# Attention block for 128 sequences: x, k and q turned by a crossbar DMA instead of by TensorE, with a new order of the work on every engine

### What is the reference?

```python
xn = layer_norm(x, norm_g, norm_b)
q = softmax((xn @ Wq + bq).reshape(B, T, H, dh), axis=-1)   # over the 32 features of a head
k = softmax((xn @ Wk + bk).reshape(B, T, H, dh), axis=1)    # over the tokens
v = (xn @ Wv + bv).reshape(B, T, H, dh)
ctx = einsum('bnhd,bnhl->bhdl', k, v)
y = einsum('bnhd,bhdl->bnhl', q, ctx).reshape(B, T, D)
scale, shift = split(silu(cond) @ emb_W + emb_b, 2)
h = layer_norm(y, sn_g, sn_b) * (1 + scale) + shift
out = x + cond * (silu(h) @ out_W + out_b)
```

### What does the change do?

x, k and q are no longer turned by TensorE. ScalarE writes the fp16 high half and VectorE the low half side by side into one tile (x16, k16, q16), in the layout in which the value stands, now from SBUF and not from a PSUM bank; SyncE issues one transposing DMA of that tile (128 x 1024 fp16, 256 KB) to xT, kT or qT. y is still turned by TensorE. k is projected for one sequence at a time, 128 columns to a matmul, into one bank. x is loaded twice: into xin for the norm, and later into xres for the residual sum. The copy of a sequence's row of factors into `tab` on VectorE is gone; ScalarE and VectorE read `tabs` itself. The loop has no separate order for the drain. The order of steps in slot n (the number is the sequence's offset):

| engine | before | after |
|---|---|---|
| PE | turn k -2, k/2, turn q -2, turn y -3, k/2, ctx -2, v, out -4, turn x +2, y -2, q | v, turn y -3, q, k, y -2, ctx -1, out -3 |
| ACT | k high -2, q high -2, u and tanh -3, ctx high -2, exp q -1, exp k, silu high -3, v high, x high +2, yhat -2 | x high +2, v high, q high -1, exp k, exp q, k high, yhat -2, u and tanh -2, ctx high -1, silu high -2 |
| DVE | q and max -1, k low -2, x stats +2, q low -2, table -3, ctx -2, k max, xhat +2, q sums -1, silu -3, v, y stats -2, k sums -1, x low +2, y -2, out -4 | k sums -2, y -3, x stats +3, k low -1, v, q sums -1, ctx -2, silu -3, q and max, out -4, k max, q low -1, xhat +3, y stats -2, x low +2 |
| POOL | mask -2, q - max -1, x rsqrt +2, ctx low -2, q -1, silu low -3, v low, y rsqrt -2, gate -4, sum -4 | mask -2, x rsqrt +3, q -1, ctx low -2, silu low -3, q - max, gate -5, y rsqrt -2, sum -6, v low |
| SP | gate -2, x +4, store -4 | x again -5, turn x +1, turn q -1, gate -3, turn k, x +7, store -7 |

```diff
--- before
+++ after
...
-UNROLL = 8
+NEK, NXT, NV = 3, 4, 4
+        yhat = over(embw, 4 * D, [2, D])
-        ek = sb("ek", [P, 2, KC, 2 * P])
-        xin = sb("xin", [P, 8, D])
+        q16 = sb("q16", [P, 2, 2, D], F16)
+        qT = sb("qT", [P, 2, 2 * KC, P], F16)
+        ek = sb("ek", [P, NEK, KC, P])
+        k16 = sb("k16", [P, 2, 2, D], F16)
+        kT = sb("kT", [P, 2, 2 * KC, P], F16)
+        xin = sb("xin", [P, 4, D])
+        xres = sb("xres", [P, 4, D])
-        xT_hi = sb("xT_hi", [P, 2, KC, 2 * P], F16)
-        xT_lo = sb("xT_lo", [P, 2, KC, 2 * P], F16)
+        x16 = sb("x16", [P, 2, 2, D], F16)
+        xT = sb("xT", [P, NXT, 2 * KC, P], F16)
-        k_hi = sb("k_hi", [P, 2, D], F16)
-        k_lo = sb("k_lo", [P, 2, D], F16)
-        qT_hi = sb("qT_hi", [P, 2, KC, P], F16)
-        qT_lo = sb("qT_lo", [P, 2, KC, P], F16)
-        ps_xT = bank("ps_xT")
-        ps_kc = bank("ps_kc")
+        ps_c = bank("ps_c")
-        ps_qy = bank("ps_qy")
+        ps_y = bank("ps_y")
...
+                for b in each(n + 1):
+                    sp.wait_ge(xl_rdy, b + 1)
+                    if b >= NXT:
+                        sp.wait_ge(k_ps, b - NXT + 1)
+                        sp.wait_ge(v_ps, b - NXT + 1)
+                        sp.wait_ge(q_ps, b - NXT + 1)
+                    sp.dma_start_transpose(xT[:, b % NXT, :, :], x16[:, b % 2, :, :].rearrange("p l d -> p (l d)")).then_inc(xT_in[b % 2], 16)
+                for b in each(n - 1):
+                    sp.wait_ge(ql_rdy, b + 1)
+                    if b >= 2:
+                        sp.wait_ge(y_ps, b - 1)
+                    sp.dma_start_transpose(qT[:, b % 2, :, :], q16[:, b % 2, :, :].rearrange("p l d -> p (l d)")).then_inc(qT_in[b % 2], 16)
...
+                for b in each(n):
+                    sp.wait_ge(kl_rdy, b + 1)
+                    if b >= 2:
+                        sp.wait_ge(ctx_ps, b - 1)
+                    sp.dma_start_transpose(kT[:, b % 2, :, :], k16[:, b % 2, :, :].rearrange("p l d -> p (l d)")).then_inc(kT_in[b % 2], 16)
+                for b in each(n + 7):
+                    if b >= 4:
+                        sp.wait_ge(xhat_rdy, b - 3)
+                    sp.dma_start(xin[:, b % 4, :], x[b]).then_inc(x_in[b % 4], 16)
...
-                        mm = pe.transpose(ps_kc[:, d, :], ek[:, pp, d, h * P:(h + 1) * P], ident[:, :])
-                        mm = pe.transpose(ps_qy[:, d, :], qn[:, p2, d * HC:(d + 1) * HC, :], ident[:, :])
-                        mm = pe.transpose(ps_xT[:, c, :], xhat[:, r % 2, c * P:(c + 1) * P], ident[:, :])
...
+                for b in each(n):
+                    token_proj(b, "v", ps_v, v32_rdy, v_ps)
...
+                for b in each(n):
+                    token_proj(b, "q", ps_q, q32_rdy, q_ps)
+                for b in each(n):
+                    weights(b, "k")
+                    pe.wait_ge(xT_in[b % 2], 16 * (b // 2 + 1))
+                    if b >= 1:
+                        pe.wait_ge(ek_rdy, b)
+                    xt = xT[:, b % NXT, :, :]
                     for d in range(KC):
                         f = slice(d * P, (d + 1) * P)
-                        mm = three(ps_kc[:, d, :], [(k_hi[:, p2, f], k_lo[:, p2, f], v_hi[:, v4, f], v_lo[:, v4, f])])
+                        mm = three(ps_k[:, d, :], [(w_hi["k"][:, c, f], w_lo["k"][:, c, f], xt[:, c, :], xt[:, KC + c, :])
+                                                   for c in range(KC)])
...
+                for b in each(n - 2):
+                    pe.wait_ge(qT_in[b % 2], 16 * (b // 2 + 1))
+                    pe.wait_ge(cl_rdy, b + 1)
+                    if b >= 1:
+                        pe.wait_ge(yhat_rdy, b)
+                    for d in range(KC):
+                        mm = three(ps_y[:, d, :], [(qT[:, b % 2, d, :], qT[:, b % 2, KC + d, :], c_hi[:, b % 2, d, :], c_lo[:, b % 2, d, :])])
+                    mm.then_inc(y_ps, 1)
+                for b in each(n - 1):
+                    pe.wait_ge(kT_in[b % 2], 16 * (b // 2 + 1))
+                    pe.wait_ge(vl_rdy, b + 1)
+                    if b >= 1:
+                        pe.wait_ge(ctx_rdy, b)
+                    for d in range(KC):
+                        f = slice(d * P, (d + 1) * P)
+                        mm = three(ps_c[:, d, :], [(kT[:, b % 2, d, :], kT[:, b % 2, KC + d, :], v_hi[:, b % NV, f], v_lo[:, b % NV, f])])
                     mm.then_inc(ctx_ps, 1)
...
+                for b in each(n + 2):
+                    act.wait_ge(xhat_rdy, b + 1)
+                    if b >= 2:
+                        act.wait_ge(xT_in[b % 2], 16 * (b // 2))
+                    nc.scalar.activation(x16[:, b % 2, 0, :], xhat[:, b % 2, :], ACT.Copy).then_inc(xh_rdy, 1)
...
+                for b in each(n - 1):
+                    act.wait_ge(qn_rdy, b + 1)
+                    if b >= 2:
+                        act.wait_ge(qT_in[b % 2], 16 * (b // 2))
+                    nc.scalar.activation(q16[:, b % 2, 0, :], qn[:, b % 2, :, :], ACT.Copy, scale=P_SCALE).then_inc(qh_rdy, 1)
...
+                for b in each(n):
+                    act.wait_ge(ek_rdy, b + 1)
+                    if b >= 2:
+                        act.wait_ge(kT_in[b % 2], 16 * (b // 2))
+                    nc.scalar.activation(k16[:, b % 2, 0, :], ek[:, b % NEK, :, :], ACT.Copy, scale=P_SCALE).then_inc(kh_rdy, 1)
...
+                for b in each(n - 1):
+                    dve.wait_ge(kh_rdy, b + 1)
+                    stt(k16[:, b % 2, 1, :].rearrange("p (c t) -> p c t", t=P), ek[:, b % NEK, :, :], P_SCALE,
+                        k16[:, b % 2, 0, :].rearrange("p (c t) -> p c t", t=P), ALU.mult, ALU.subtract).then_inc(kl_rdy, 1)
...
+                for b in each(n - 1):
+                    dve.wait_ge(qh_rdy, b + 1)
+                    stt(q16[:, b % 2, 1, :].rearrange("p (h d) -> p h d", d=DH), qn[:, b % 2, :, :], P_SCALE,
+                        q16[:, b % 2, 0, :].rearrange("p (h d) -> p h d", d=DH), ALU.mult, ALU.subtract).then_inc(ql_rdy, 1)
...
+                for b in each(n + 2):
+                    dve.wait_ge(xh_rdy, b + 1)
+                    tt(x16[:, b % 2, 1, :], xhat[:, b % 2, :], x16[:, b % 2, 0, :], ALU.subtract).then_inc(xl_rdy, 1)
...
```

More of the change, by code:

```diff
@@ L183, in cond_attention @@
         o_fac_rdy, oscale_rdy, ohi_rdy, osplit_rdy = (sem(k) for k in ("o_fac_rdy", "oscale_rdy", "ohi_rdy", "osplit_rdy"))
-        x_in = [sem(f"x_in{r}") for r in range(8)]
+        x_in = [sem(f"x_in{r}") for r in range(4)]
+        xres_in = [sem(f"xres_in{r}") for r in range(4)]
         gate_in = [sem(f"gate_in{r}") for r in range(4)]
@@ L195, in cond_attention, with each, slots @@
         q_ps, q32_rdy, qmx_rdy, qd_rdy, qe_rdy, qsum_rdy, rq_rdy, qn_rdy = (sem(k) for k in ("q_ps", "q32_rdy", "qmx_rdy", "qd_rdy", "qe_rdy", "qsum_rdy", "rq_rdy", "qn_rdy"))
-        qT_ps, qTh_rdy, qTl_rdy = (sem(k) for k in ("qT_ps", "qTh_rdy", "qTl_rdy"))
+        qh_rdy, ql_rdy = (sem(k) for k in ("qh_rdy", "ql_rdy"))
         y_ps, yst_rdy, ymv_rdy, yve_rdy, yrs_rdy, ynm_rdy, yhat_rdy = (sem(k) for k in ("y_ps", "yst_rdy", "ymv_rdy", "yve_rdy", "yrs_rdy", "ynm_rdy", "yhat_rdy"))
-        yT_ps, tab_rdy, u_rdy, th_rdy, s_rdy, sh_rdy, sl_rdy = (sem(k) for k in ("yT_ps", "tab_rdy", "u_rdy", "th_rdy", "s_rdy", "sh_rdy", "sl_rdy"))
+        yT_ps, u_rdy, th_rdy, s_rdy, sh_rdy, sl_rdy = (sem(k) for k in ("yT_ps", "u_rdy", "th_rdy", "s_rdy", "sh_rdy", "sl_rdy"))
         o_ps, o1_rdy, o2_rdy, o3_rdy = (sem(k) for k in ("o_ps", "o1_rdy", "o2_rdy", "o3_rdy"))
         block = ctx.enter_context(nc.Block())
[L205 to L232, removed]
+        FIRST, LAST = -10, B + 10
+        def each(b):
+            return (b,) if 0 <= b < B else ()
+        def slots(one, before):
+            for n in range(FIRST, LAST):
                 if n in before:
                     before[n]()
[L235 to L239, removed]
+                one(n)
         KEYS = "kvq"
-        def pair_half(r, lag):
-            return ((r - lag) // 2) % 2, (r - lag) % 2
         @block.sync
@@ L266, in load_rest, with one @@
                 load_w("o", out_W)
[L268 to L271, removed]
+            def one(n):
+                for b in each(n - 5):
+                    if b >= 4:
+                        sp.wait_ge(o3_rdy, b - 3)
+                    else:
+                        sp.wait_ge(wsum_rdy, 2)
+                    sp.dma_start(xres[:, b % 4, :], x[b]).then_inc(xres_in[b % 4], 16)
+                for b in each(n + 1):
[10 more added lines that the diff above has]
+                    sp.dma_start_transpose(qT[:, b % 2, :, :], q16[:, b % 2, :, :].rearrange("p l d -> p (l d)")).then_inc(qT_in[b % 2], 16)
+                for b in each(n - 3):
+                    if b >= 4:
                         sp.wait_ge(o2_rdy, b - 3)
@@ L274, in one @@
                         sp.wait_ge(emb_ps, 2)
[L275 to L282, removed]
```

(136 more changed lines are left out.)

405 lines of the change are left out of this document (140 added, 265 removed).

### Where does the old version spend its time?

How to read it: one execution, slowest core, us unless ns; L and a number is a source line. 1 busy time by engine, 2 the same in 40 slices (tenths; PEclk the granted TensorE clock), 3 DMA queues, 4 the chain that set the end, 5 groups by cost and what they waited for, 6 DMA issues and landing times.

```text
span 1805.2 us, 38058 instructions
## 1 busy us (share of the span) xinstructions
PE 1756.6 (97%) x12917; PEld 1174.9 (65%) x12917; DVE 1369.6 (76%) x3129; ACT 1136.4 (63%) x2725; POOL 1335.4 (74%) x1302
## 2 busy tenths in 40 slices
PE   7599999999999999999999999999999999999996
PEld 5366666666666666666666666666666666666663
DVE  5577777777777777777877777777777777777775
ACT  4366666666666666666666666666666666666664
POOL 0467777777777777777777777777777777777777
PEclk9899999999999999999999999999999999999999
DMA  5011121121221121211221211211211211212211
GB/s 198 30 36 54 54 71 54 54 71 53 55 70 54 57 68 53 63 62 54 64 61 53 71 54 53 71 54 54 71 54 54 71 53 54 70 54 58 66 42 53
DMA packets 58806, 110.46 MB, mean 61 GB/s; under 512 B 6364, under 2 KB 6392, under 8 KB 58616
## 3 DMA queue, kind: packets, MB, share of 16 engines
q1 hardware_dynamic: 58560, 108.03, 19.6%
q10 hardware_dynamic: 56, 0.01, 0.0%
HBM read 74.46 MB, written 33.55 MB: 60 GB/s over the span
## 4 chain that ended last, share of the span: by engine, by line
PE 91%; issue 3%; POOL 2%; DVE 2%; ACT 1%; DMA 0%; POOLq 0%; ACTq 0%; DVEq 0%
PE ps_k L298 18%; PE ps_q L298 18%; PE ps_o L298 18%; PE ps_v L298 17%; PE ps_qy L298 5%; PE ps_kc L298 5%; PE ps_xT L433 3%; PE ps_qy L403 3%; PE ps_kc L394 3%; PE ps_yT L412 3%; POOL w_o L891 0%; ACT w_v L529 0%; POOL v_lo L882 0%; POOL w_lo_o L851 0%; POOL qn L876 0%
## 5 line engine op out<-in xcount | busy, mean ns | idle before, releaser
L529 ACT ACTIVATE w_v<-ps_yT,tab 128x128 f32<-128x128 f32 x512 | 192.5, 456 | 151.7 <-DVE tab L733 151.7
L871 POOL TENSOR_TENSOR c_lo<-w_k,c_hi 128x512 f16<-128x512 f32 x128 | 148.4, 1160 | 187.1 <-ACT c_hi L543 187.1
L298 PE MATMUL ps_k<-xT_lo,w_hi_k 128*128 128x256 f16 x1024 | 279.1, 273 | 0.0
L298 PE MATMUL ps_k<-xT_hi,w_lo_k 128*128 128x256 f16 x1024 | 279.1, 273 | 0.0
L298 PE MATMUL ps_k<-xT_hi,w_hi_k 128*128 128x256 f16 x1024 | 279.1, 273 | 0.0
L582 ACT ACTIVATE yhat<-ps_qy,ynm,yrs 128x512 f32<-128x512 f32 x128 | 99.5, 778 | 275.8 <-DVE ynm L797 275.8
L891 POOL TENSOR_TENSOR w_o<-w_o,embw 128x512 f32<-128x512 f32 x128 | 162.8, 1272 | 118.0 <-DVE w_o L802 118.0
L558 ACT ACTIVATE ek<-ps_k,knb,qk_fac 128x128 f32<-128x128 f32 x512 | 224.8, 445 | 7.6 <-DVE knb L751 7.6
L776 DVE BATCH_NORM_STATS2 yst<-ps_qy 128x6 f32<-128x512 f32 x128 | 89.5, 699 | 171.6 <-PE ps_qy L298 171.6
L876 POOL TENSOR_TENSOR qn<-qe,rq 128x512 f32<-128x512 f32 x128 | 173.2, 1353 | 49.1 <-DVE rq L762 49.1
L298 PE MATMUL ps_o<-w_hi_o,s_hi 128*128 128x512 f16 x512 | 194.1, 379 | 3.3 <-POOL s_lo L879 3.3
(11 more groups left out here) (150 smaller groups left out, 4930.6 us busy)
## 6 DMA issues: line engine op xcount, KB each, us to landing
xin<-in_x_dram SPq DMA_DIRECT2D x128, 256.0 KB, 2.9
embw<-in_cond_dram SPq DMA_DIRECT2D x128, 256.0 KB, 4.0
out_dram<-w_q SPq DMA_DIRECT2D x128, 256.0 KB, 3.2
embw<-in_L_cond_emb_W_dram SPq DMA_DIRECT2D x1, 2048.0 KB, 15.8
w_k<-in_L_cond_Wk_dram SPq DMA_DIRECT2D x4, 256.0 KB, 4.3
w_v<-in_L_cond_Wv_dram SPq DMA_DIRECT2D x1, 1024.0 KB, 7.3
w_q<-in_L_cond_Wq_dram SPq DMA_DIRECT2D x1, 1024.0 KB, 9.5
w_o<-in_L_cond_out_W_dram SPq DMA_DIRECT2D x1, 1024.0 KB, 17.8
```

Of the source, the lines that this page charges most:

```text
L298: mm = pe.matmul(out_ap, lhsT, rhs, start=(at == 0), stop=(at == total - 1))
L529: u = nc.scalar.activation(u32[:, p3, c, :], ps_yT[:, c, :], ACT.Identity, bias=tab[:, (r - 3) % 4, T_B + c:T_B + c + 1], scale=tab[:, (r ...
L871: tt(c_lo[:, p0, :, :], ctx32[:, p0, :, :], c_hi[:, p0, :, :], ALU.subtract).then_inc(cl_rdy, 1)
```

### What were the times without the change?

| | before |
|---|---|
| time, median of 3 runs | 1805.55 us (1804.7 to 1807.1) |
| the profiled execution: its own time, and its span | 1806.97 us, 1805.2 us |
| mean granted TensorE clock | 0.994 of full speed |
| busy: PE, DVE, POOL, ACT | 1756.6 (97%), 1369.6 (76%), 1335.4 (74%), 1136.4 us (63%) |
| chain that ended last, by engine | PE 91%, issue 3%, POOL 2%, DVE 2%, ACT 1% |
| DMA: moved, mean rate, share of the 16 engines in the main queue | 110.46 MB, 61 GB/s, 19.6% |
| longest waits of PE | 27.2 us for xhat, in 5 waits; 4.6 us for the low half of k, in 2 |

### What was predicted before the run?

The prediction took TensorE to bound the kernel, before at 13.47 us a sequence and after at about 12.2. Its sum was 1805 - 160 + 20 = 1665 us, taken as 1660, range 1628 to 1790.

### What happened to the run time?

Run time went up by 1.2%.

The kernel after takes 1827.69 us (median of 4 runs, 1826.35 to 1828.36) against 1806.22 us before: a ratio of 1.0119, 95% interval 1.0101 to 1.0136. It is slower by about 21 us, and about 168 us slower than the 1660 us forecast. The profiled execution took 1828.36 us, with a span of 1826.6 us.

A forecast was written before the change was run, and what follows sets the result against it.

The forecast's parts named there:

- TensorE loses three groups of transposes, k's projection costs 0.1 us more, and a slot would be 12.2 us: On TensorE: 1.32 us of transposes go, k's projection becomes 2.68 us; about 12.2 us a sequence, 160 us less in all.
- VectorE and GpSimd lose little and stay at 10.4 and 10.3 us a slot: VectorE and GpSimd keep their work of 10.4 and 10.3 us a sequence, 85% of TensorE's 12.2, so TensorE stays the limit.
- Slips of 0.1 us a sequence at handovers with 1 us of slack: At several handovers between engines with about 1 us of slack: slips of about 0.1 us a sequence, 15 us in all.
- The layout by hand: Engines' work laid out in the new order: each fits, with about 1 us slack at y's variance rsqrt and GpSimd's low halves.
- 5 us more in fill and drain: At the kernel's start and end: 5 us added, part of the 20 us set against the 160 us gain.
- The strongest way to slower: crossbar DMAs that land after 10 us: Transposing DMAs landing only after 10 us make 14 us a sequence, about 1875 us; slower overall was given 0.23.

### Why was the prediction wrong?

The change was forecast to take 1660 us (its own sum gave 1665), and it took 1827.69 us against 1806.22 us before. **Main cause: in the new order VectorE operations that take two tensors from SBUF start beside GpSimd operations on 512 elements and are held until these end, 2.6 us a slot, so that VectorE needs 12.9 us of a 13.6 us slot where it needed 10.4 us, and GpSimd, working in order, stands still 2.2 us a slot for the variance of y that VectorE then delivers late.** With y's statistics alone moved ahead of the held operation the kernel took 1763.78 us. With the two GpSimd operations behind which VectorE was held most cut to one element (so that their other 511 elements are left out), and nothing else changed, it took 1651.17 us: TensorE, the DMAs and the rest of the change do not stand in the way. TensorE's busy time did fall, from 1756.6 to 1626.9 us, but it stood idle 1.2 us a slot for the normalized y, which needs that variance.

Names used below: ynm is minus the mean of y times the inverse root of its variance, on one element a partition; km and knb are the two steps to the shift of k's softmax, on four elements; the silu product and xhat (the normalized x) have 512. All run on VectorE. The gate product and the residual sum are GpSimd's last two operations on the output, with 512 elements.

- *TensorE loses three groups of transposes, k's projection costs 0.1 us more, and a slot would be 12.2 us.* Right. One group of transposes is left, k's 48 matmuls took 2.68 us against 2.62 us before, and with the two GpSimd operations cut short the slot was 12.2 us with TensorE busy all the time.
- *VectorE and GpSimd lose little and stay at 10.4 and 10.3 us a slot.* This is the step that failed: VectorE needed 12.9 us and GpSimd 11.0 us. The durations were taken from a trace in which each operation stood in its place: before, ynm and knb ran while GpSimd was idle (0.17 us each). In the new order knb runs behind the start of the gate product and ynm behind that of the residual sum, and they took 1.16 and 1.20 us; with km and the silu product the four grew by 2.6 us. GpSimd is held in turn: its inverse root of y's variance went from 0.55 to 0.92 us and its mask product from 1.04 to 1.45 us, beside the low halves of x and k that VectorE now takes from SBUF. Reductions were not held: q's maximum, over 512 elements in SBUF, took 0.69 us in both kernels. The Trainium skill, page "SBUF — State Buffer", section "Who interferes with whom", says that a VectorE instruction with two SBUF inputs contends with a GpSimd instruction that reads SBUF, that copy, cast and tensor_scalar can too in their two-port modes, and that the one to issue first keeps the shared port to its end. The traces agree for GpSimd's operations on 512 elements: ynm and knb end with the one beside them, and xhat, where it starts beside one, shortly behind it (1.2 to 1.5 us); they take 0.16 and 0.54 us when none runs. They do not for GpSimd's inverse root on one element: with y's statistics moved, knb started beside it and took 0.16 us.
- *Slips of 0.1 us a sequence at handovers with 1 us of slack.* Missed by more than ten times: the slot of 13.6 us is 1.4 us above TensorE's 12.2. The layout by hand had named the right place, the inverse root (rsqrt) of y's variance on GpSimd, but put y's statistics on VectorE at once behind knb, the low half of q and xhat, all taken as short. With these statistics moved to before km and knb the kernel took 64 us less, and GpSimd's wait for the variance was gone. But VectorE was then held at xhat and the low half of x, which took 1.5 and 1.6 us instead of 0.5 and 0.7 us, both on the chain that ended last.
- *5 us more in fill and drain.* Not seen: outside the 128 slots there are 1826.6 - 128 x 13.64 = 81 us, and there were 1805.2 - 128 x 13.47 = 81 us before.
- *The strongest way to slower: crossbar DMAs that land after 10 us.* Not what happened. They landed in 3.1 to 4.3 us, TensorE waited 3.0 us in all for one, and with plain DMAs of the same bytes, which turn nothing, in their place the kernel took 1826.77 us, the same. The slower side came by a way that the forecast did not name.

Two tensors from SBUF are not the only condition: rewritten as a tensor_scalar with one, knb on four elements stayed at 1.2 us, while ynm on one element fell to 0.2 us. With km, knb and ynm rewritten the kernel took 1803.86 us, 24 us less than the kernel after, and with ynm alone 1805.56 us in one run, 22 us less. Nor did it help to make GpSimd wait for knb and ynm: both fell to 0.16 us, xhat was held 1.5 us in their place, and the kernel took 1827.45 us. Each time a hold was taken away so, another grew; with y's statistics moved and ynm rewritten as well the kernel took 1767.95 us, no less than with the move alone. That the low halves of x, k and q are now taken from SBUF and no longer from PSUM puts three more such operations into the slot; how much of the loss is theirs was not tried, and the split of the loss between VectorE's holds and GpSimd's own work and waits stays open: moving y's statistics gave 64 us by the order alone, and cutting the two GpSimd operations took away holds and 2.1 us a slot of GpSimd's work at once. A kernel with all the work and no holds was not tried.

### What carries over to other kernels?

When a change reorders or moves work between VectorE and GpSimd, do not carry durations over from the old trace one by one: lay the two engines' operations on one time axis and add, for every VectorE operation that takes two tensors from SBUF (and for a tensor_scalar on more than one element), the rest of the GpSimd operation beside it; reductions keep their length. Check the other direction as well. An operation of 0.16 us can take 1.2 us there, and VectorE, busy 76% of the span before, was busy 92% of it after. Work taken off TensorE pays only as far as the next in-order engine keeps up: here 1.3 us a slot came off TensorE, and 2.4 us were added to VectorE.

### What did the runs show of the hardware?

- A VectorE scalar_tensor_tensor on one element a partition, both tensors in SBUF, took 0.16 us alone and 1.21 us beside a GpSimd operation on 512. A tensor_scalar on one element was not held (0.21 us), on four elements (1.20 us) and on 512 (1.50 against 0.54 us) it was. bn_stats of a PSUM bank took 0.70 us beside a GpSimd operation and 0.69 us alone, and reductions of an SBUF tile kept their 0.67 to 0.69 us beside one. Beside GpSimd's inverse root on one element a scalar_tensor_tensor on four took 0.16 us.
- It goes both ways: GpSimd's inverse root on one element took 0.55 us beside VectorE's low half of x with one tensor in PSUM, and 0.93 us with both in SBUF. Its mask product took 1.04 us beside none of VectorE's two-tensor operations and 1.49 us beside the low half of k.
- A crossbar DMA of 256 KB in fp16, SBUF to SBUF, landed in 3.1 to 4.3 us, a plain one of the same tiles in 2.3 to 3.9 us. It kept SyncE 1.23 to 1.47 us against 0.47 us, and the three of a slot took the queue's share from 39.4 to 59.0%. None of it cost time here: with plain ones the kernel took 1826.77 us.
